# Moving four matmuls of an output projection to other places in the queue of TensorE

## The diff under test

The numbers of matmuls of the second half behind levels 0 to 4 were 5, 2, 2, 8 and 7; they become 5, 0, 0, 9 and 10. Nothing else is changed.

```diff
-            SECOND = {0: range(5), 1: range(5, 7), 2: range(7, 9), 3: range(9, 17), 4: range(17, 24)}
+            SECOND = {0: range(5), 3: range(5, 14), 4: range(14, 24)}
             FIRST = {5: range(12), 6: range(12, 24)}
```

## What the kernel has to compute

```python
# r, k, v, g, w: projections of the mixed, normalised input; 16 heads of 64
def step(S, inputs):
    r_t, k_t, v_t, w_t = inputs
    kv = k_t[..., :, None] * v_t[..., None, :]
    out_t = jnp.einsum('bhn,bhnm->bhm', r_t, u[None, :, :, None] * kv + S)
    S = kv + w_t[..., :, None] * S
    return (S, out_t)
_, outs = jax.lax.scan(step, S0, (rh, kh, vh, wh))
out = (out - mean) * jax.lax.rsqrt(var + EPS)          # per head
out = out.reshape(Bq, Tq, Cq) * ln_gamma + ln_beta
out = out * g
return jnp.einsum('bta,ca->btc', out, W_o)             # W_o: the projection that is moved
...
x = x + attention(layernorm(x))
x = x + layernorm(x) @ factors / sqrt(8) + bias
```

## Where the time went without the edit

| what | us |
|---|---|
| time, median of 3 (lowest to highest) | 3298.75 (3296.85 to 3299.48) |
| the profiled execution: its time, its span | 3301.3, 3299.5 |
| TensorE busy over the whole span | 3035.7 (92%) |
| stretch 2050 to 2840 (steady steps of the recurrence): TensorE busy | 766.82 of 790.00, granted clock 1.00 |
| the same stretch: VectorE, ScalarE, GpSimd busy | 593.56, 502.51, 231.57 |
| one step: level 1 of TensorE starts | 2307.06 |
| the same step: level 2 starts | 2311.18 |
| the same step: level 3 starts | 2315.05 |
| the same step: level 4 starts | 2319.02 |
| the same step: level 5 starts | 2322.90 |
| GpSimd scales k for level 2 | 2308.30, for 1.30 |
| VectorE scales r for level 3 (after its diagonal copy) | 2311.42, for 0.67 |

### One profiled run, no edit

How to read it: one execution, slowest core, us unless ns; L and a number is a source line. 1 busy time by engine, 2 the same in 40 slices (tenths; PEclk the granted TensorE clock), 3 DMA queues, 4 the chain that set the end, 5 groups by cost and what they waited for, 6 DMA issues and landing times. The chain is left out here.

```text
span 3299.5 us, 61488 instructions
## 1 busy us (share of the span) xinstructions
PE 3035.7 (92%) x22368; PEld 2362.9 (72%) x22368; DVE 1883.5 (57%) x2578; ACT 1241.7 (38%) x2109; POOL 963.3 (29%) x685
## 2 busy tenths in 40 slices
PE   5896799999999999988999769999999999779999
PEld 2331588888888888866888557777777778668887
DVE  6984655564445545545454167777777777343332
ACT  4775222232222322212222156666666666222221
POOL 1100444343343434413344023333322323012221
PEclk9997899999999999988999868999999999989999
DMA  7555533353334533333332333444444444222221
GB/s 217 189 184 167 162 117 126 122 179 121 120 127 145 155 122 117 126 111 120 119 120 92 88 113 116 136 130 124 129 130 125 134 131 122 99 101 89 89 88 65
DMA packets 332950, 418.17 MB, mean 127 GB/s; under 512 B 33760, under 2 KB 199136, under 8 KB 332736
## 3 DMA queue, kind: packets, MB, share of 16 engines
q1 hardware_dynamic: 332736, 415.04, 39.6%
HBM read 270.77 MB, written 142.61 MB: 125 GB/s over the span
## 5 line engine op out<-in xcount | busy, mean ns | idle before, releaser
L731 POOL TENSOR_TENSOR p_xx<-p_h 128x512 f32<-128x512 f32 x256 | 392.3, 1534 | 998.8 <-DVE p_prod L783 876.3
L892 PE MATMUL p_out<-p_hi,p_whi 128*128 128x512 f32 x1536 | 604.2, 393 | 5.3 <-DVE p_wlo L770 5.3
L892 PE MATMUL p_out<-p_lo,p_whi 128*128 128x512 f32 x1536 | 605.1, 394 | 0.0
L892 PE MATMUL p_out<-p_hi,p_wlo 128*128 128x512 f32 x1536 | 604.0, 393 | 0.0
L783 DVE SCALAR_TENSOR_TENSOR p_prod<-p_mix,p_maa,p_xx 128x512 f32<-128x512 f32 x256 | 192.0, 750 | 633.1 <-issue 466.6
L844 ACT ACTIVATE p_stage<-p_out 128x512 f32<-128x512 f32 x256 | 153.2, 598 | 780.7 <-PE p_out L892 780.7
L1323 ACT COPY r_rbd<-r_rb 64x512 f32<-64x512 f32 x448 | 282.8, 631 | 327.2 <-DVE r_rb L1184 303.5
L1135 POOL TENSOR_TENSOR r_kb<-r_kb,r_decays 128x512 f32<-128x512 f32 x192 | 227.4, 1184 | 564.5 <-PE r_a L1485 470.1
L775 DVE TENSOR_TENSOR p_lo<-p_xf,p_hi 128x512 fp32r<-128x512 f32 x256 | 364.9, 1434 | 0.2
L892 PEld LDWEIGHTS p_out<-p_hi,p_whi 128*128 128x128 f32 x1536 | 291.7, 190 | 69.3 <-issue 5.8
L892 PEld LDWEIGHTS p_out<-p_hi,p_wlo 128*128 128x128 f32 x1536 | 291.5, 190 | 64.6
(11 more groups left out here) (135 smaller groups left out, 4998.2 us busy)
## 6 DMA issues: line engine op xcount, KB each, us to landing
p_h<-hT SPq DMA_DIRECT2D x256, 256.5 KB, 2.9
p_factor<-in_factors SPq DMA_DIRECT2D x128, 256.0 KB, 2.8
n_x<-in_hidden SPq DMA_DIRECT2D x32, 512.0 KB, 6.4
hT<-n_h SPq DMA_DIRECT2D x64, 256.0 KB, 2.5
wT<-n_stage SPq DMA_DIRECT2D x64, 256.0 KB, 2.0
kT<-p_stage SPq DMA_DIRECT2D x64, 256.0 KB, 2.1
rT<-p_stage SPq DMA_DIRECT2D x64, 256.0 KB, 2.1
gT<-p_stage SPq DMA_DIRECT2D x64, 256.0 KB, 2.1
```

The costliest lines, as they stand in the source:

```text
L731: pool.tensor_tensor(xx[:, b % 2, :], h[:, b, 0:WIN], h[:, b, 1:WIN + 1], ALU.subtract).then_inc(xx_ready.sem, 1)
L892: mm = pe.matmul(ps_out[n % 4][:], left, right, start=b == 0 and xs is hi and ws is w_hi, stop=b == CB - 1 and xs is lo)
```

## Forecast, written ahead of the run

TensorE was taken to set the pace: 0.30 us won for each of two groups, 0.60 us a step, 16.8 us over 28 steps, less 1 or 2 us of waits, gave 3283 us, range 3277 to 3294.

## Timing with the edit

Run time went down by 0.56%.

The changed kernel took 3280.59 us (median of 5, 3278.51 to 3283.86) against 3298.75 us for the kernel before beside it: ratio 0.9944, 95% interval 0.9933 to 0.9956. That is 18.2 us or 0.55% faster, 2.4 us less than the 3283 us that were forecast. The profiled execution's span is 3279.5 us.

A forecast was written before the change was run, and what follows sets the result against it.

The forecast's parts named there:

- TensorE sets the pace, its own queue is what counts: In the stretch the change touches: TensorE busy 766.82 of 790.00 us, hardly waiting; its matmuls stay, only switches of kind change.
- Each group of two costs 0.76 us: Behind levels 1 and 2: last output product to level takes 1.74 us with two W_o matmuls, 0.98 without.
- A matmul added to a long group costs 0.23 us, 0.92 for four: Behind levels 3 and 4: six matmuls start within 1.38 us, so two more cost 0.46 us.
- The sum, 0.60 us a step, 16.8 us, less 1 or 2 us of waits: Steps 4 to 31: 0.30 us won for each of two groups, over 28 steps, less short waits in some.
- Levels 2 and 3 can start sooner, level 3 just in time, 1 or 2 us for waits: Level 2 at 2310.4, GpSimd's factor ready 2309.60; level 3 at 2313.5, ScalarE's placing ends 2313.38; waits about 0.1 us.
- The way to the other side, levels that can't start sooner, up to 3325 us: ScalarE's placing or GpSimd's factor comes late; four moved matmuls, 0.93 us a step, add 26 us; slower given 0.07.

## Review

### Why the prediction was right

The main cause of the 18.2 us: TensorE, which sets the pace of the recurrence, goes from the levels' matmuls to those of W_o and back two times less in each of 28 steps, and each time cost about 0.35 us beside the W_o matmuls themselves. This is shown by leaving one W_o matmul, instead of two, in each of the two places: half of the work was moved, but the time was 3298.5 us against 3301.3 us for the kernel before beside it (ratio 0.9987), and the interval from the output product to the level was 1.52 us with one, 1.74 with two and 0.98 with none. Moving work alone wins next to nothing (2.7 us); emptying the place wins nearly all.

- *TensorE sets the pace, its own queue is what counts.* Right. It is busy 766.82 of 790 us before and 764.40 after, at a granted clock of 1.00 in both, and the stretch with the projection shrank from 867 to 848 us.
- *Each group of two costs 0.76 us.* Right for the interval: the output product to level 2 went from 1.75 to 0.98 us, to level 3 from 1.74 to 0.98 or 1.04. The 0.98 had been read in an early chunk of the kernel before, which has no W_o work there, and held. Left out were 0.05 us in the level behind the group.
- *A matmul added to a long group costs 0.23 us, 0.92 for four.* Right, slightly less: 2.04 to 2.25 us for one more behind level 3, 1.82 to 2.49 for three more behind level 4, 0.88 together.
- *The sum, 0.60 us a step, 16.8 us, less 1 or 2 us of waits.* The mechanism was right and the size a little small: the steps without the loop's pause went from 27.66 to 26.92 us, 0.74, and to 26.89 us, 0.77, in the two where the placing comes early enough. The missing terms are 0.04 from the line above, 0.05 us in each of levels 2 and 3, which hand over after 1.08 us behind W_o matmuls and after 1.03 behind an output product, and 0.02 in the twelve matmuls behind level 5 (2.97 to 2.95). Over all steps, those with the pause too, the mean fell by 0.68 us, 19 us over 28 steps; 1.9 us that W_o matmuls wait more for VectorE are in it.
- *Levels 2 and 3 can start sooner, level 3 just in time, 1 or 2 us for waits.* Right, and it was the narrow place. In the changed kernel ScalarE's placing of r ends 0.07 to 0.15 us ahead of level 3. Where it is 0.15, from the start of the last output product to the handover of level 3 it takes 2.02 us; in the 12 of 27 steps where level 3 starts 0.05 us later it also hands over 0.05 us later, 2.12 in all; in the others it takes 2.03 to 2.12, but for two steps in which TensorE pauses for no engine that the profile names. If all over 2.02 us is put down to the placing, that is about 1.8 us over 28 steps (an estimate from these rows).
- *The way to the other side, levels that can't start sooner, up to 3325 us.* It didn't come, but it is real. With the five matmuls behind level 0 taken away instead, level 1 waited for GpSimd's factor, started 1.43 us after the start of the transposes, which take 0.85, and the kernel was slower than before: 3311.3 against 3299.6 us, of which the steps themselves are about 5 us. There the time from one level to the next had fallen below what GpSimd needs from the end of the level (0.2 us, 1.5 us of work, 0.2 us to the next start); behind levels 1 and 2 two output products of about 1 us each are left and cover it.

What the price is made of is half settled. Extra matmuls with zeros as weights were put in the two emptied places. One in the levels' own float32 and half tile cost 0.11 us and let the next level's passes in between its own. One of W_o's type in that half tile cost 0.32 us, one in float32 on the whole 128x128 tile 0.50 us; both started 0.1 us late and let nothing in. So either difference from the levels' matmuls is enough. Between whole-tile float32 transposes and W_o matmuls there is next to no price: a group cut in two by eight transposes cost 0.08 us more. The Trainium skill, "TensorEngine Tiling (Array Packing)", section "Key Properties", says that changing the tiling mode drains TensorE. The trace agrees where the tile changes from 128x64 to the whole array: there the first weight load starts only with its own matmul (2310.52 us in the kernel before), while behind a matmul of the same kind it starts 0.05 us ahead. But the matmul of another type in the same tile took 0.32 us and had no load ahead either, and that is no change of tile, so that sentence alone doesn't explain the price. The loads that aren't made ahead show how the price is paid, not why: whether TensorE drains at a change of type, no run here shows.

### What to carry to other kernels

Where TensorE is the pace and its queue mixes kinds of matmuls, count how often it goes from one kind to the other, not only the work: read the distance from start to start across such a place, with and without the group, and compare it with the distance inside a long group. Gather fillers into as few groups as the waits allow, best next to transposes, where one more group cost 0.08 us here. Before a place is emptied, add up what the other engines need from the end of one level to the start of the next: with 2 us of other matmuls left there it won about 0.35 us a place, with the sums and transposes alone (1.4 us) it lost 0.4 us in each step without the loop's pause.

### What the runs showed of the hardware that was not expected

- A matmul of another type in the same 128x64 tile of the array costs 0.32 us between float32 matmuls, against 0.11 us for one in float32, although it has one pass instead of two and 64 columns.
- Once per pass of the loop (every second step) TensorE pauses amid the 16 records of the bonus sums, put down to no engine: 1.5 to 2.4 us over the usual 0.58 us before and 1.5 to 2.1 after. It comes always behind the 13th of them in the kernel before, the changed kernel and those with the same number of matmuls, behind the 9th in the kernel with four more records a pass of the loop (the extra matmul of W_o's type), and behind the 5th in both kernels with eight more (the extra float32 matmuls). So it lies a fixed number of matmuls into the loop and not at a certain instruction; its cause stays open. Its length differs from pass to pass and kernel to kernel, and with it the time: in the kernel with the extra half-tile float32 matmuls it was up to 2.7 us, and the time lay 12 us above the changed kernel's where the steps without it say 6.
